# LayerNorm's normalisation moved from ScalarE to one VectorE instruction in an audio-tower layer

## What was changed

In each of the six places (two LayerNorms, three tiles) VectorE no longer makes the shift; in its place in the queue it now normalises the whole tile in one tensor-scalar instruction, with the mean and the inverse root as columns. ScalarE's six passes leave its queue. The wait that keeps the third tile from overwriting the first one's buffer goes over to VectorE.

```diff
         @block.scalar
-            def normalise(dst, src, key, j, done):
-                m = TILES[j][1]
-                act.wait_ge(shift_s[key], j + 1)
-                nc.scalar.activation(dst, src, ACT.Identity, scale=moment[key][0:m, j, 3:4],
-                                     bias=moment[key][0:m, j, 4:5]).then_inc(done, 1)
...
-            h_normalise(0)
             wf_high(0)
             unit_tanhs(2, 0)
             h_high(0)
             unit_tanhs(2, 1)
-            h_normalise(1)
             wqkv_high(0)
             wf_high(1)
             h_high(1)
-            h_normalise(2)
...
-            f_normalise(0)
             wf_high(6)
             f_high(0)
-            f_normalise(1)
             wf_high(7)
             f_high(1)
-            f_normalise(2)
             f_high(2)
...
         @block.vector
-            def mean_shift(key, j):
-                v = moment[key][0:TILES[j][1], j, :]
+            def normalise(key, j):
+                m = TILES[j][1]
+                v = moment[key][0:m, j, :]
+                norm, turned_s, done = {"h": (norm1, h_turned, h_normed), "f": (norm2, f_turned, h2_normed)}[key]
                 dve.wait_ge(rstd[key], j + 1)
-                nc.vector.tensor_scalar(v[:, 4:5], v[:, 0:1], v[:, 3:4], -1.0, ALU.mult, ALU.mult).then_inc(shift_s[key], 1)
+                if j == 2:
+                    dve.wait_ge(turned_s, 1)
+                nc.vector.tensor_scalar(norm[0:m, j % 2, :], h[0:m, j, :], v[:, 0:1], v[:, 3:4], ALU.subtract, ALU.mult).then_inc(done, 1)
...
             aggregate("y", 2)
-            mean_shift("h", 0)
+            normalise("h", 0)
             y_scale(1)
             add_eps("y", 2)
...
             y_scale(2)
-            mean_shift("h", 1)
+            normalise("h", 1)
             statistics("h", 2)
             h_low(0)
             aggregate("h", 2)
             add_eps("h", 2)
-            mean_shift("h", 2)
+            normalise("h", 2)
             h_low(1)
...
             add_attention(1)
-            mean_shift("f", 0)
+            normalise("f", 0)
             statistics("f", 1)
...
             unit_bit(7, 3)
-            mean_shift("f", 1)
+            normalise("f", 1)
             add_attention(2)
             f_low(0)
...
             f_low(1)
-            mean_shift("f", 2)
+            normalise("f", 2)
```

More of the change, by code:

```diff
@@ L172, in audio_tower @@
         eps_added, rstd = ({n: sem(f"{s}_{n}") for n in KEYS if n != "x"} for s in ("eps_added", "rstd"))
-        shift_s = {n: sem(f"shift_{n}") for n in ("h", "f")}
         (h_normed, h_turned, hT_hi_s, hT_lo_s, h_biased) = map(sem, ("h_normed", "h_turned", "hT_hi_s", "hT_lo_s", "h_biased"))
@@ L610, in wf_high @@
                 nc.scalar.activation(unit_of(wf_hi, u), src, ACT.Copy).then_inc(wf_hi_s, 1)
[L612 to L616, removed]
             def h_high(j):
@@ L658, in ffn_bias_out @@
                 nc.scalar.activation(f_bias[:], o_bank[:], ACT.Copy).then_inc(f_bias_ready, 1)
[L660 to L664, removed]
             def f_high(j):
```

## The computation

```python
# x: (128, 375, 64); per sequence 23 patches of 16 frames -> 1024 features -> 512
h = layer_norm(patches(x), g1, b1) @ W + b
h = layer_norm(h, g2, b2)
h = h + attention(layernorm(h))      # 16 heads of 32, 4 groups, rotary positions, causal
h = h + ffn(layernorm(h))            # one 512x512 weight, made from tanh'd bits

def layernorm(x, eps=1e-5):          # the two that the change touches
    m = mean(x); v = var(x)
    return (x - m) / sqrt(v + eps)
```

## Where the time went without the edit

| | |
|---|---|
| time, median of 3 | 119.01 us (118.99 to 120.26) |
| span of the profiled execution, slowest core | 117.4 us (cores from 114.0 to 117.4) |
| TensorE matmul busy | 87.8 us, 75% |
| VectorE busy | 84.1 us, 72% |
| ScalarE busy | 52.9 us, 45% |
| GpSimd busy | 65.4 us, 56% |
| chain that ended last | PE 33%, DVE 31%, issue 11%, DMA 10%, POOL 7%, ACT 2% |

### Profiler output for the unedited kernel

One profiled execution on the slowest core, in us unless ns is written; L12 is line 12 of the kernel. 1 busy time (PEld: TensorE's weight loads), 2 busy tenths in 40 slices (PEclk: granted clock), 3 DMA queues, 4 the chain that ended last, 5 costly groups with the idle time before them and its releaser, 6 DMA issues.

```text
span 117.4 us, 1523 instructions; the slowest of 8 cores (114.0 to 117.4 us)
## 1 busy us (share of the span) xinstructions
PE 87.8 (75%) x476; PEld 65.6 (56%) x476; DVE 84.1 (72%) x159; ACT 52.9 (45%) x85; POOL 65.4 (56%) x72
## 2 busy tenths in 40 slices
PE   6962998849999239579996007996489996299991
PEld 3332775536545136459995007875377884186890
DVE  0046629976599985799899899977997489950431
ACT  4228450354460657991958500189592031632200
POOL 8704052350084698974983591595989374488000
PEclk9999999995999995999999955899855999755999
DMA  3989999999999218084990002700800000000222
GB/s 74 195 202 306 308 321 318 329 269 295 324 294 328 90 22 335 11 335 106 271 346 10 3 0 45 313 0 17 329 17 0 0 3 0 0 0 0 78 91 94
DMA packets 7178, 17.83 MB, mean 152 GB/s; under 512 B 1057, under 2 KB 3873, under 8 KB 6146
## 3 DMA queue, kind: packets, MB, share of 16 engines
q1 hardware_dynamic: 7170, 17.74, 48.4%
HBM read 16.98 MB, written 0.75 MB: 151 GB/s over the span
## 4 chain that ended last, share of the span: by engine, by line
PE 33%; DVE 31%; issue 11%; DMA 10%; POOL 7%; SPq 4%; ACT 2%; DVEq 0%; POOLq 0%
DMA row_stage<-in_x_rows 10%; DVE wqkv_lo L975 5%; PE acc L333 4%; PE acc L335 4%; PE acc L334 4%; DVE h L1000 4%; POOL qkv L795 4%; DVE stats L939 3%; PE s_bank L424 3%; DVE k_diag L1055 3%; PE unit_bank L489 3%; PE o_bank L436 3%; DVE x_stage L1032 2%; PE s_bank L333 2%; PE s_bank L334 2%
## 5 line engine op out<-in xcount | busy, mean ns | idle before, releaser
L333 PE MATMUL acc<-weights,acts 128*128 128x512 f32 (+3 forms) x40 | 17.3, 433 | 4.2 <-DVE acts L982 2.5
L334 PE MATMUL acc<-weights,acts 128*128 128x512 f32 (+3 forms) x40 | 16.5, 412 | 0.0
L335 PE MATMUL acc<-weights,acts 128*128 128x512 f32 (+3 forms) x40 | 16.5, 412 | 0.0
L333 PEld LDWEIGHTS acc<-weights,acts 128*128 128x128 f32 (+2 forms) x40 | 8.0, 200 | 10.5 <-DVE acts L982 5.7
L982 DVE SCALAR_TENSOR_TENSOR acts<-x_stage,columns,acts 128x368 fp32r<-128x368 f32 x8 | 5.1, 672 | 9.2 <-ACT acts L577 9.2
L424 PE MATMUL s_bank<-k_diag,qkv 128*32 128x92 f32 x128 | 4.4, 302 | 7.6 <-DVE qkv L1060 7.6
L335 PEld LDWEIGHTS acc<-weights,acts 128*128 128x128 f32 (+2 forms) x40 | 8.0, 201 | 2.0
L778 POOL TENSOR_TENSOR weights<-w_stage,weights 128x512 fp32r<-128x512 f32 x3 | 3.9, 1285 | 9.4 <-ACT weights L581 9.4
L784 POOL TENSOR_TENSOR unit_stage<-unit_stage 128x512 f32<-128x512 f32 x6 | 7.9, 1332 | 1.8 <-ACT unit_stage L600 1.8
L334 PEld LDWEIGHTS acc<-weights,acts 128*128 128x128 f32 (+2 forms) x40 | 8.1, 202 | 1.4
L333 PE MATMUL acc<-hT_hi,wqkv_hi 128*128 128x368 f32 x24 | 8.2, 343 | 0.8 <-DVE hT_lo L975 0.8
(11 more groups left out here) (146 smaller groups left out, 244.2 us busy)
## 6 DMA issues: line engine op xcount, KB each, us to landing
unit_stage<-in_ffn_units SPq DMA_DIRECT2D x3, 1024.0 KB, 4.8
x_stage<-in_ffn_units SPq DMA_DIRECT2D x3, 1024.0 KB, 5.2
row_stage<-in_ffn_units SPq DMA_DIRECT2D x2, 1024.0 KB, 9.3
w_stage<-in_W SPq DMA_DIRECT2D x3, 512.0 KB, 10.5
w_stage<-in_Wqkv SPq DMA_DIRECT2D x3, 512.0 KB, 14.3
x_stage<-in_x_turned SPq DMA_DIRECT2D x3, 368.0 KB, 8.6
row_stage<-in_x_rows SPq DMA_DIRECT2D x2, 512.0 KB, 12.0
w_stage<-in_Wo SPq DMA_DIRECT2D x1, 1024.0 KB, 7.4
```

The source lines that it names most:

```text
L333: nc.tensor.matmul(bank, lh, rh, start=first, stop=False)
L334: nc.tensor.matmul(bank, lh, rl, start=False, stop=False)
L335: return nc.tensor.matmul(bank, ll, rh, start=False, stop=last)
```

## Forecast, written ahead of the run

VectorE's queue was taken to end last around both normalisations. 119.0 us before, plus 1.5 in the first stage and 0.8 in the second, gave 121.3 us, range 119.4 to 123.0; slower by over 1% had chance 0.72.

## Measured

The edit cost 2.5% of the run time.

The changed kernel took 121.98 us (median of 4, 121.09 to 123.16) beside 119.64 us of the kernel before: a ratio of 1.0247, 95% interval 1.0189 to 1.0304. Measured again on another occasion, beside the experiments, it took 120.70 us against 118.97 us: 1.0147 (1.0079 to 1.0214). It is slower, by 1.5% in the second measurement and 2.5% in the first. A ratio leaves out executions in which the cores of one die ran slower than the other's, or which took markedly longer than the kernel's fastest, so it is not the quotient of the two medians, and where no execution is left there is none. In the first profile TensorE's mean granted clock was 0.80 to 0.84 on every core, where the kernel before had 0.84 to 0.91; in the repeat the mean over cores and runs was 0.88 for both, so the repeat is the cleaner size of the change.

The account below looks back on a forecast made before the run.

Parts of the forecast that it names:

- The price of a pass: Both LayerNorms: a 512-column VectorE pass from and to SBUF should take about 0.47 us alone.
- an end 0.29 us behind GpSimd: Ahead of the first transposes: each pass sits out up to 1.27 us of GpSimd subtraction, ending about 0.29 us behind it.
- The first stage: First normalisation, ahead of the attention: VectorE's three new passes, waiting for GpSimd, cost 1.5 us together.
- 0.5 us to the first pass: First normalisation: about 0.5 us later, as the scaling behind the pass waited out the same GpSimd subtraction anyway.
- 1 us more: First normalisation: second and third passes hold up statistics and low halves, partly within TensorE's slack, about 1 us more.
- The second stage: Second normalisation: two passes ahead of the low half that releases the second transposes cost 0.8 us together.
- a possible meeting with GpSimd: Second normalisation: one of the two passes may meet a GpSimd pass of 0.7 us, within the 0.8 us.
- ScalarE's freed time: ScalarE's passes: the freed 0.81 us is off the path, as the transposes of tile 1 wait for VectorE.

## Review

### Why the prediction was right, and which steps of it missed

**The main cause.** The kernel became slower because the passes ahead of the attention wait for GpSimd. On VectorE the pass over 128x512 from and to SBUF takes 0.55 us alone and 1.48 us when a GpSimd subtraction of 1.27 us has begun less than 0.1 us before it, and each of these three passes is released by the same GpSimd operation that the subtraction follows. The first scores came 1.6 to 1.7 us later, counted from the VectorE operation just ahead of the first pass. With the passes changed to a stand-in form that leaves the mean out and reads one of its two tensors from PSUM, in the same place of the queue, they took 0.75 us with GpSimd at work, the first scores came 0.3 us later than before the change, and the kernel took 0.997 of the time before (0.989 to 1.005). With GpSimd held until each pass was done, they took 0.55 us, the first scores again came 0.3 us later, and the kernel took 1.005 (0.999 to 1.011), against 1.015 (1.008 to 1.021) of the change as it is, measured again.

The Trainium skill, "SBUF — State Buffer", section "Who interferes with whom", says that `tensor_scalar` can enter a mode that uses both ports, that it then contends with GpSimd, and that "Issue order, not op shape, decides who blocks". The traces agree: 1.48 us behind GpSimd, 0.55 us ahead of it. The same section of the Trainium skill has an instruction with at most one SBUF input, outside these modes, free of it. The 0.75 us beside a running subtraction agree.

**The direction and size.** Forecast were 121.3 us and a loss of 2.3 us; measured were 121.98 us, and 120.70 us in the repeat, a loss of 2.3 and 1.7 us by the medians. Both lie inside the range of 119.4 to 123.0. That the first measurement hits the forecast to some tenths is partly luck: it holds time that a lower granted clock cost (below), which the forecast did not have.

**The price of a pass: slightly low.** The forecast of 0.47 us alone came from a pass of 256 columns with one column operand, whose 0.34 us alone and 0.15 us left behind GpSimd rather give 0.49; this one has 512 and two, and took 0.53 to 0.55. The forecast of an end 0.29 us behind GpSimd was met exactly: 38.25 against 37.96 us.

**The first stage, forecast 1.5 us: 1.6 to 1.7, with one step missed, the third pass.** The times here are means over the cores, counted from the VectorE operation just ahead of the first pass. The forecast gave 0.5 us to the first pass and 1 us to the other two together. Where the first pass waited, the scaling behind it ended 0.4 us later (2.2 against 1.8). The second took 1.48 us where the shift took 0.21, and the first low half behind it began at 7.2 us in these cores, at 5.6 before. The third waited as long and added nothing that the traces show: at the second low half, behind it, the delay was 1.3 us (10.1 against 8.8). One core of the changed kernel's first profile, where only the third pass waited, had its first scores at 32.4 us, where the cores of the kernel before had 32.4 to 33.1 and the other seven 33.7 to 34.9. So the "1 us more" was the second pass alone; no run took one pass alone in all cores.

On the way to the scores the delay shrinks and comes back. The third low half was only 0.7 us later (12.6 against 11.9), as VectorE's low half of the weight ahead of it took 1.36 us where it took 2.22 before. The first shuffle for the rotary positions was 1.6 us later again (18.2 against 16.5): in seven cores it waited for ScalarE's copy of the first projection, in the eighth for a low half of the weight that met a GpSimd subtraction (3.24 us).

**The second stage, forecast 0.8 us: 0.6 to 0.7 in the stage, hardly in the time.** With only the three passes ahead of the last product on VectorE, the second transposes there began 11.1 us behind the attention's first addition in every core, where it had been 10.5 to 10.6, and the last transpose 0.7 us farther behind it in the mean (16.6 against 15.9 us). The forecast's parts were others: 0.26 us for each of two passes and a possible meeting with GpSimd. The two took 0.53 and 0.55 us where the shifts took 0.21, and neither waited for GpSimd in any core, so that the sum came near is luck. The third pass did wait (0.75 to 1.22 us), but TensorE went on to the transposes behind it from other matmuls without idling. That kernel's time was 1.0011 of the kernel before (0.9958 to 1.0065), so at most 0.65%. In its trace the stretch from that addition to the last instruction grew by 0.5 us (25.2 against 24.6, mean of the cores); the time does not resolve it.

**ScalarE's freed time** bought nothing, as forecast: 4.3 us less work, and in both stages the transposes or their copies still waited for VectorE.

**What the forecast did not see: TensorE's clock.** The eight matmuls for the weight behind the third transposes ran in the changed kernel wholly or in part at the lower of the two clocks in seven of eight cores, in six in the repeat, and in none of the kernel before. In core 0 they took 3.62 us at a granted clock of 0.50, where they took 1.89 at 1.00 before. There the clock had not fallen in the idle time of 1.99 us just ahead of them (1.50 before): in core 0 of both kernels it was at 0.50 from 40 us on, ahead of the second transposes, and rose again at 43.5 us in the kernel before, at 53.4 in the changed one. In four of the other cores it fell, or fell a second time, about the third transposes and the eight matmuls. Nor is it shown that the passes cause it, as it did the same in three of eight cores with only the last three passes moved, whose first stage is that of the kernel before. With one matmul of ones in that idle time the eight ran at the full clock in all cores, and the kernel still took 1.014 (1.007 to 1.020): VectorE's last low half of the weight then met a GpSimd subtraction (3.2 us), and the first scores came as late as without it.

**The first measurement's 2.5% against 1.5% in the repeat.** In the first profile of the changed kernel the granted clock was 0.81 in place of 1.00 for most of the time behind 55 to 60 us, in all eight cores, and the stretch from the first scores to the last instruction took 47.6 us in the mean of the cores. In the repeat no core showed 0.81, and the stretch took 45.9. The same level stood in two cores of the kernel before and in four of the kernel with GpSimd held. So the change does not bring it by itself, and 1.5% is the better size of the change; what sets that level stays open.

### What to carry to other kernels

Before a pass moves from ScalarE to VectorE, look at what GpSimd does at the moment the pass is released: 0.55 us became 1.48 us in 22 of 24 cases, since the same GpSimd instruction released the pass and let GpSimd's next one start. If the move is wanted, let GpSimd wait for the pass, or look for a form that does not wait for it: holding GpSimd, and a stand-in with one of two tensors in PSUM, each took all but 0.3 us of the stage's 1.6 to 1.7 away here. Neither made the kernel measurably faster than before. And do not add up such waits: of three passes of 1.48 us the first cost 0.4 us, as the operation behind it had waited for the same subtraction before, the second, ahead of the low half that releases the next transposes, cost 1.27, and the third nothing that showed.

### What the runs showed of the hardware beyond that

The wait is lost by very little: a VectorE pass that began 0.06 us behind GpSimd's subtraction sat out all of its 1.27 us, and one whose record starts at the same 0.01 us took 1.55 us (core 5 of the kernel with only the first three passes moved, at 35.63 us), while the statistics over one SBUF tensor ran through such a subtraction in 0.68 us (in the kernel before, at 43.91 us, with GpSimd busy from 43.71 to 44.97). TensorE's clock is not read off the idle time just ahead: behind 1.99 us idle, eight matmuls took 3.62 us in one core, where the granted clock stayed at 0.50 from 39.8 to 53.4 us, and 1.89 us in another, where it had risen to 1.00 at 46.6.
